# Post-norm transformer pair on eight cores: the FFN's last output block by token halves, value projection behind it, query and key units alternating

## The diff under test

The FFN's last output block is computed in two halves of 256 tokens, the first half normalised while the second is multiplied. Behind it, still in the FFN's program, eight of the sixteen value tiles (two of four units) are projected. Query and key units alternate instead of standing one kind after the other; each group is read back between the later units, and scores of the first heads are computed inside the projections. The low parts of all weight units are made by GpSimd instead of VectorE. The layout in DRAM keeps four heads side by side. The other eight value tiles come in thirds from just before the head loop, and the output projection's pieces move to earlier heads. The sums that are computed stay the same. The diff, cut to its core:

```diff
-    take_of = {last_unit(j) + 4: j for j in range(KT)}
+    take_of = {last_unit(j) + 4: j for j in range(KT - 2)}
     TURNED_EARLY = 6
+    LAST_J = KT - 1
+    EARLY_VALUES = [(0, 0), (1, 0), (0, 1), (1, 1), (0, 2), (0, 3), (1, 2), (1, 3)]
...
-                sp.wait_ge(weights.w_lo, UNITS)
-                sp.dma_start(stage[:].rearrange("p (u n) -> p u n", u=2), next_weight[0:2].rearrange("u p n -> p u n")).then_inc(staged, 16)
-                sp.wait_ge(staged, 16)
+                for u in range(2):
+                    sp.wait_ge(weights.w_lo, UNITS - 1 + u)
+                    units.load(sp, u)
+                for u in range(2, 4):
+                    units.load(sp, u)
...
+                act.wait_ge(tail_ready, 1)
+                a.copy(yT[:, LAST_J - 1, :], ps[:, 1, :]).then_inc(y_taken, 1)
+                act.wait_ge(weights.scaled, UNITS)
+                units.split_hi(act, 0)
+                take_last(0)
+                units.split_hi(act, 1)
+                ln.scalar(act, 0, 0, x1[:, 0, :])
+                take_last(1)
+                tile_hi(0)
+                tile_hi(1)
+                take_value(0)
+                ln.scalar(act, 1, 2, x1[:, 2, :])
+                take_value(1)
+                tile_hi(2)
+                take_value(2)
+                tile_hi(3)
+                for m in range(3, 6):
+                    take_value(m)
+                act.wait_ge(value_done, 6)
+                units.split_hi(act, 2)
+                for m in range(6, 8):
+                    take_value(m)
...
+                add(LAST_J - 1)
+                add_last(0)
+                ln.vector(dve, 0, 0, *tiles[0:2], begun=True)
+                ln.on_vector(dve, 0, 1, tiles[1])
+                add_last(1)
+                tile_lo(0)
+                tile_lo(1)
+                ln.vector(dve, 1, 2, *tiles[2:4], begun=True)
+                ln.on_vector(dve, 1, 3, tiles[3])
+                tile_lo(2)
+                tile_lo(3)
...
+                units.split_lo(pool, 0)
+                pool.wait_ge(tail_ready, 3)
+                units.split_lo(pool, 1)
+                units.split_lo(pool, 2)
...
+                def last_products(h, chunks):
+                    for c in chunks:
+                        u, k = divmod(LAST_J * CH + c, KT)
+                        u += UP_UNITS
+                        if h == 0 and k == 0:
+                            pe.wait_ge(weights.w_lo, u + 1)
+                        if c == 0:
+                            pe.wait_ge(y_taken, LAST_J - 1 + h)
+                        for wa, wb in PASSES:
+                            mm = nc.tensor.matmul(ps[:, h, 0:OWN], w[:, u % weights.W_SLOTS, wa, k * P:(k + 1) * P],
+                                                  inter[:, wb, c, h * OWN:(h + 1) * OWN], start=(c == 0 and (wa, wb) == PASSES[0]),
+                                                  stop=(c == CH - 1 and (wa, wb) == PASSES[-1]))
+                    return mm
...
+                def value(m):
+                    g, t = EARLY_VALUES[m]
+                    if m < 2:
+                        pe.wait_ge(units.lo, 2 * m + 2)
                     else:
-                        pe.wait_ge(ln.x_ready, t + 1)
-                    if n >= 3:
-                        pe.wait_ge(x2_lo, n - 2)
+                        pe.wait_ge(value_taken, m - 1)
+                    pe.wait_ge(x2_lo, t + 1)
                     for kt in range(KT):
-                        m = nc.tensor.transpose(turned_tile(n)[:, kt, :], x1[:, t, kt * P:(kt + 1) * P], ident[:])
-                    m.then_inc(x2_turned, 1)
+                        for wa, wb in PASSES:
+                            mm = nc.tensor.matmul(ps[:, m % 2, 0:OWN], xT[:, wa, kt, t * P:(t + 1) * P],
+                                                  units.w[:, g, wb, kt].rearrange("p a i -> p (a i)"),
+                                                  start=(kt == 0 and (wa, wb) == PASSES[0]),
+                                                  stop=(kt == KT - 1 and (wa, wb) == PASSES[-1]))
+                    mm.then_inc(value_done, 1)
...
+                in_first = KT - split_k
+                last_products(0, range(in_first))
+                pe.wait_ge(weights.scaled, UNITS)
+                for j in range(TURNED_EARLY):
+                    turn(j)
+                last_products(0, range(in_first, in_first + KT))
+                turn(LAST_J - 1)
+                last_products(0, range(in_first + KT, CH)).then_inc(tail_ready, 1)
+                last_products(1, range(4))
+                turn_last(0)
+                last_products(1, range(4, CH)).then_inc(tail_ready, 1)
+                turn_last(1)
+                turn_tile(0)
+                turn_tile(1)
+                value(0)
+                value(1)
+                turn_tile(2)
+                value(2)
+                turn_tile(3)
+                for m in range(3, 8):
+                    value(m)
...
+class Projections:
+    FIRST_QK, FIRST_LATE, UNITS = 2, 2 + 2 * QK_GROUPS, 3 * QK_GROUPS
+    def __init__(self, nc, ctx, stage, wide, source):
+        sem = lambda name: ctx.enter_context(nc.semaphore(f"unit_{name}"))
+        self.nc, self.source = nc, source
+        self.raw = stage[:].rearrange("p (s n) -> p s n", s=2)
+        self.w = wide[:].rearrange("p (s c k a i) -> p s c k a i", s=2, c=2, k=KT, a=2)
+        self.loaded = [sem(f"loaded{s}") for s in range(2)]
+        self.hi, self.lo, self.used = sem("hi"), sem("lo"), sem("used")
+    def raw_half(self, u, half):
+        return self.raw[:, (u + 1) % 2, half * KT * P:(half + 1) * KT * P]
+    def w_half(self, u, comp, half):
+        return self.w[:, u % 2, comp, half * KT // 2:(half + 1) * KT // 2].rearrange("p k a i -> p (k a i)")
+    def load(self, sp, u):
+        if u >= 2:
+            sp.wait_ge(self.lo, 2 * (u - 1))
+        sp.dma_start(self.raw[:, (u + 1) % 2, :], self.source[u]).then_inc(self.loaded[u % 2], 16)
+    def split_hi(self, act, u):
+        act.wait_ge(self.loaded[u % 2], 16 * (u // 2 + 1))
+        if u >= 4:
+            act.wait_ge(self.used, u - 3)
+        for half in range(2):
+            self.nc.scalar.copy(self.w_half(u, HI, half), self.raw_half(u, half)).then_inc(self.hi, 1)
+    def split_lo(self, pool, u):
+        for half in range(2):
+            pool.wait_ge(self.hi, 2 * u + half + 1)
+            self.nc.gpsimd.tensor_tensor(self.w_half(u, LO, half), self.raw_half(u, half),
+                                         self.w_half(u, HI, half).bitcast(F32), ALU.subtract).then_inc(self.lo, 1)
...
-                         src[comp, g, first:first + HEADS_PER_LOAD].rearrange("h a j t -> (a j) h t")).then_inc(loaded, 16)
+                         src[comp, g, part_of_group * J:(part_of_group + 1) * J].rearrange("j a h t -> (j a) h t")).then_inc(loaded, 16)
...
-    V_HEADS = (QK_GROUPS - 1) * GROUP
+    V_GROUPS, V_PARTS, V_BEFORE = 2, 3, 5
+    V_HEADS = V_GROUPS * TILES * V_PARTS - V_BEFORE
+    PIECES_AT = V_HEADS + 1
+    SCORES_IN = {(5, 0): 0, (5, 3): 1, (5, 6): 2, (6, 0): 3, (7, 0): 4, (7, 3): 5, (7, 6): 6}
+    O_IN = {21: ((1, (1,), 0),), 22: ((1, (1,), 1),), 23: ((0, (0, 1), 0),), 24: ((0, (0, 1), 1),), 25: ((0, (0, 1), 2),),
+            26: ((0, (0, 1), 3),), 27: ((1, (1,), 2), (1, (1,), 3)), 28: ((0, (0, 1), 4),), 29: ((1, (1,), 4),),
+            31: ((0, (0, 1), 5),)}
...
+                units.load(sp, 4)
+                units.load(sp, 5)
+                group_after = {1: 0, 2: 1, 4: 2, 6: 3}
+                for q in range(QK_UNITS):
+                    dst = k_out if q % 2 else q_out
+                    sp.wait_ge(out_lo, 2 * q + 2)
                     for comp in range(2):
                         for ab in range(2):
-                            sp.dma_start(dst[comp, u % QK_GROUPS, :, ab],
-                                         rows[:, u % 2, comp, ab, 0:tokens(u)].bitcast(F32)).then_inc(stored[u % 2], 16)
-                for s in range(2):
-                    sp.wait_ge(stored[s], QK_UNITS // 2 * 64)
-                for n in range(HEAD_SLOTS):
-                    load_heads(sp, n, q_out, k_out, q_sb, k_sb, maxima.loaded[n])
-                for u in range(QK_UNITS + 2, UNITS):
-                    load_unit(u)
-                for p in range(2):
+                            sp.dma_start(dst[comp, q // 2, :, ab],
+                                         rows[:, q % 2, comp, ab, 0:tokens(q)].bitcast(F32)).then_inc(stored[q % 2], 16)
+                    if FIRST_QK + q + 4 < units.UNITS:
+                        units.load(sp, FIRST_QK + q + 4)
+                    if q in group_after:
+                        load_group(group_after[q])
+                load_group(HEAD_SLOTS - 1)
+                for p in range(STAGES):
                     load_piece(p)
-                load_group(HEAD_SLOTS)
-                load_group(HEAD_SLOTS + 1)
-                for p in range(2, STAGES):
-                    load_piece(p)
```

(129 more changed lines are left out.)

242 lines of the change are left out of this document (94 added, 148 removed).

## The computation

```python
# x: (4, 512, 1024)
x = LN(x + x @ (W * blockmask).T)                       # layer 0 attention: masked linear
x = LN(x + (silu(x @ Wg.T) * (x @ Wu.T)) @ Wd.T)        # layer 0 FFN, 2752 wide, NF4 weights decoded
q, k, v = rotary(x @ wq), rotary(x @ wk), x @ wv        # layer 1 attention, 32 heads of 32, causal
x = LN(x + softmax(mask(q @ k.T / sqrt(32))) @ v @ wo)
w = softmax(sum(q_e * k_e) / sqrt(32))                  # layer 1 FFN: 8 low-rank experts over one linear
x = LN(x + x @ W.T + b + sum_e w_e * (x @ A_e.T) @ B_e.T)
```

## The kernel as it stood

| | |
|---|---|
| median of 3 runs | 808.85 us |
| profiled execution, its own time | 809.69 us |
| span of the core shown | 808.0 us |
| TensorE matmul busy | 684.0 us (85%) |
| VectorE, ScalarE, GpSimd busy | 560.8, 456.6, 354.5 us |
| granted TensorE clock, mean of core 7 | 0.935 |
| DMA queue of the kernel's transfers | 120.87 MB, 53.0% of 16 engines' span |

### Its profile

The page is one execution under the profiler, slowest core; times in us unless marked ns, Lnnn a source line. Parts: engine busy times, 40 slices in busy tenths (PEclk is TensorE's granted clock), DMA queues, the critical chain, the costliest instruction groups (busy, mean ns, idle before and its releaser), DMA issues. The chain is left out here.

```text
span 808.0 us, 9797 instructions; the slowest of 8 cores (795.6 to 808.0 us)
## 1 busy us (share of the span) xinstructions
PE 684.0 (85%) x3662; PEld 564.7 (70%) x3662; DVE 560.8 (69%) x752; ACT 456.6 (57%) x554; POOL 354.5 (44%) x247
## 2 busy tenths in 40 slices
PE   0449959899999999999999967779916999997695
PEld 0338748788888888888888857768805887766684
DVE  2587576499999999889897855947623355457656
ACT  1445556499998998899897504223200543463331
POOL 3258006877777888777665606600000442220110
PEclk9969969999999999999999987889968899999699
DMA  7985123357767767667767322353579451044321
GB/s 208 308 255 164 53 78 105 104 160 206 190 191 192 198 187 194 183 181 204 190 190 177 96 104 92 120 193 110 203 184 258 118 137 36 2 150 134 138 77 52
DMA packets 41170, 123.63 MB, mean 153 GB/s; under 512 B 5249, under 2 KB 10657, under 8 KB 39586
## 3 DMA queue, kind: packets, MB, share of 16 engines
q1 hardware_dynamic: 40482, 120.87, 53.0%
q10 hardware_dynamic: 640, 2.13, 1.0%
HBM read 115.61 MB, written 7.34 MB: 152 GB/s over the span
## 5 line engine op out<-in xcount | busy, mean ns | idle before, releaser
L704 PE MATMUL ffn_ps<-xT,nf_w 128*128 128x512 f32 x1032 | 237.0, 392 | 7.2 <-PEq L337 5.0
L704 PEld LDWEIGHTS ffn_ps<-xT,nf_w 128*128 128x128 f32 x1032 | 195.1, 189 | 48.9 <-issue 8.2
L293 POOL TENSOR_TENSOR nf_w<-stage,nf_w 128x1024 fp32r<-128x1024 f32 x65 | 156.5, 2408 | 5.2
L291 POOL CAST nf_w<-stage 128x1024 fp32r<-128x1024 f32 x65 | 67.6, 1040 | 125.5 <-DVE stage L284 71.6
L721 PE MATMUL ffn_ps<-ffn_inter,nf_w 128*128 128x512 f32 x528 | 120.3, 390 | 0.0
L263 ACT ACTIVATE ffn_ramps<-nf_code 128x1024 f32<-128x1024 int32 x118 | 115.5, 1012 | 0.0
L721 PEld LDWEIGHTS ffn_ps<-ffn_inter,nf_w 128*128 128x128 f32 x528 | 99.0, 188 | 20.8 <-POOL ffn_inter L677 0.3
L272 DVE SCALAR_TENSOR_TENSOR ffn_ramps<-nf_below,ffn_ramps 128x1024 f32<-128x1024 f32 x59 | 72.4, 1226 | 26.5 <-ACT ffn_ramps L263 26.3
L1290 PE MATMUL l_ps<-xT,wide 128*128 128x256 f32 (+1 forms) x384 | 75.3, 363 | 14.1 <-DVE wide L1109 14.1
L263 ACT ACTIVATE stage<-nf_code 128x1024 f32<-128x1024 int32 x65 | 68.5, 1053 | 28.5 <-DMA nf_code<-in_codes 20.3
L1290 PEld LDWEIGHTS l_ps<-xT,wide 128*128 128x128 f32 x384 | 66.1, 214 | 23.1 <-issue 9.4
(11 more groups left out here) (145 smaller groups left out, 890.4 us busy)
## 6 DMA issues: line engine op xcount, KB each, us to landing
nf_code<-in_codes SPq DMA_DIRECT2D x65, 512.0 KB, 5.2
nf_scale<-in_scales SPq DMA_DIRECT2D x130, 256.0 KB, 4.3
stage<-in_qkv_w SPq DMA_DIRECT2D x10, 1024.0 KB, 7.6
l_k<-between_k SPq DMA_DIRECT2D x24, 256.0 KB, 6.7
l_m_raw<-in_attn_mask SPq DMA_DIRECT2D x8, 512.0 KB, 13.8
l_w_raw<-in_attn_w SPq DMA_DIRECT2D x8, 512.0 KB, 11.0
between_k<-o_rows SPq DMA_DIRECT2D x16, 256.0 KB
stage<-in_o_w SPq DMA_DIRECT2D x8, 512.0 KB, 3.4
```

Of the source, the lines that this page charges most:

```text
L291: self.nc.gpsimd.tensor_copy(slot[:, HI, :], self.value(u)).then_inc(self.w_hi, 1)
L293: self.nc.gpsimd.tensor_tensor(slot[:, LO, :], self.value(u), slot[:, HI, :].bitcast(F32), ALU.subtract).then_inc(self.w_lo, 1)
L704: mm = nc.tensor.matmul(ps[:, m, :], w[:, u % weights.W_SLOTS, wa, kt * P:(kt + 1) * P], xT[:, wb, kt, :], start=(kt == 0 and (wa, wb) == ...
```

## Timing with the edit

Run time went down by 3.7%.

The changed kernel takes 0.9632 of the time before, 95% interval 0.9555 to 0.9709: about 779 us against 808.66 us, 30 us less. It stands on three executions of 782.85, 775.64 and 777.09 us; two slow runs of 788.15 and 797.18 us, in each of which two cores side by side had a mean clock of 0.91 to 0.92, are left out. The profiled execution is the one of 782.85 us, on its slowest core, core 1, 781.1 us. Core 7, whose rows stand ahead of the prediction, spans 765.9 us here against 808.0 us. The cores differ more than before (763.7 to 781.1 us), because the granted clock of cores 0 and 1 stayed at 0.81 for most of the head loop. The other two executions do not show this (mean clock of these cores 0.946 to 0.958, here 0.930 and 0.934), so that this trace is some 6 us longer than the other two.

A forecast was written before the change was run, and what follows sets the result against it. TensorE's idle time was taken as what can be won: about 47 us with the clock, and 47 - 2.6 - 7 - 4 - 2 = 31 us, less 1 us for the head loop, leaves 30 us, or 779 us, between 764 and 796 us.

The forecast's parts named there:

- the hole behind the FFN: Where the FFN's last block is added, normalised, turned and split: TensorE busy 7.2 of 20 us, 12.8 us idle.
- 7 us kept for the second half's normalisation and the hand-over: Behind the FFN: normalisation still shows past 6.5 us of value tiles; with first tile's split and layer 1 hand-over, 7 us stay.
- 2.6 us for narrower matmuls: FFN's last block: 66 matmuls of 512 columns at 232 ns become 132 of 256 at 136 ns, costing 2.6 us more.
- 16.8 + 3.7 + about 9 us idle and some clock: Layer 1: idle at key stores and read-back, early unit, late unit with maxima row; lower clock perhaps 5 us around all holes.
- 4 us for late loads: SyncE's single order: a unit load behind a wait for stores before a read-back may come late; 4 us kept.
- 2 us for the row of maxima: Before the first head: the row of maxima on its way still leaves about 2 us of waiting.
- GpSimd's low parts (2.39 us each half of a unit) hide behind a projection of 6.5 us.: Query and key projections: low parts made on GpSimd were to be hidden, with no cost entered in the sum.
- The head loop gets as much shorter while TensorE still bounds it: Head loop: eight value tiles (26 us) move behind the FFN, and the loop shortens by as much while TensorE bounds it.
- 1 us for other engines: Head loop: the shorter loop meets ScalarE's and VectorE's own pace, costing 1 us.
- The other side, six unit loads late by 5 us each, 812 us: Projections: competing DMA takes back the 30 us; head loop waits another 3 us for exponentials; no separate chance given.

## Afterwards

### Why the prediction was right, and in which steps it was not

I predicted 779 us and a win of 30 us from TensorE's idle time; the measured ratio of 0.963 is 779 us. The main cause is shown: the stretch from layer 1's first projection to its first head went from 127.9 to 94.1 us (medians of eight cores), because keys and queries are stored, read back and first scored between the projections. Putting the read-back behind all units brought 13.7 us of it back and the kernel from 0.963 to 0.981 of the time before; putting the four query units ahead of the four key units as well brought another 12.4 us and 0.988. Of these 12.4 us some 3.6 are waits for weights, which alternating long and short units avoids; most of the rest is a later read-back, because in that order VectorE's last outputs stood behind GpSimd's low parts (5.57 us for two instructions instead of 1.42). Splitting the FFN's last block into token halves is the second cause: with the block in one piece the kernel took 0.9725 and the stretch from the FFN's first down product to the first projection 10.3 us more. The cheaper DRAM layout, alone on the kernel before, gave 0.6%. The total came out right by luck in its parts: my sum had 7.8 us too little for the hole behind the FFN, 2.9 us too much for the projections and the read-back, and 6.4 us too much for the head loop.

- **7 us kept for the second half's normalisation and the hand-over, and 2.6 us for narrower matmuls, of the 12.8 us idle behind the FFN.** Missed. That left 3.2 us to be won; 11.0 us were (12.7 us more time for 23.7 us of value tiles). TensorE's waits there were 0.5 + 1.6 + 0.4 + 0.8 = 3.2 us, because the first half is normalised under the second half's products and the second half under 48 value matmuls of 6.0 us. Of the 132 matmuls of 256 columns 114 took 14.4 us on core 7 (3.11 + 4.56 + 6.71, 126 ns each), so all of them cost 1.3 us more than 66 of 512 columns at 232 ns and not 2.6, and the transposes ran at a granted clock of 1.00 instead of 0.81.
- **The read-back and the unit waits, 16.8 + 3.7 + about 9 us idle and some clock, less 4 us for late loads and 2 us for the row of maxima.** Right in mechanism. Of 28.5 us (with the 5 us for the clock) 25.6 were won: the stretch became 33.8 us shorter, of which 60 value matmuls that left it are 8.2 (136 ns each). TensorE's idle time there fell by 18.3 us, and its busy time by 7 us more than these matmuls account for, at a granted clock of 0.94 instead of 0.85; for the clock I had 5 us in all stretches together. On core 7 the waits for weights fell from 14.1 us (5.2 of them right ahead of the first projection, part of the 12.8 us above) to none, those for keys from 15.9 to 1.1 us, and that for the row of maxima from 3.8 us to none, for which I had kept 2. One unit load did come late, 10.3 us from issue to landing against a median of 6.0, but not behind a wait for stores, as I had feared: such waits took SyncE 2.1 us in all, and the DMA share stood at 1.03 while the load was on its way.
- **"GpSimd's low parts (2.39 us each half of a unit) hide behind a projection of 6.5 us."** This is the step that failed. They hide from TensorE, but they hold up VectorE: a join (the addition that ends a rotation) of 512 columns with both inputs in SBUF took 2.78 us beside them and 0.71 us without (1.80 against 0.79 us in the mean of eight), the rotated outputs and the row maxima behind them came late, and TensorE waited 10.7 us for maxima on core 7. With the low parts on VectorE these waits were 7.0 us, the stretch 7.3 us less (shorter on all eight cores), and the kernel took 0.9541 of the time before, 0.9497 to 0.9584, which overlaps the changed kernel's interval. I had costed the engine that does the work, not the one beside it. The Trainium skill, in "SBUF — State Buffer", section "Who interferes with whom", states that a VectorE instruction with two SBUF inputs contends with a GpSimd instruction that reads SBUF. It calls the contention on the port pair that the two share an exclusive lock. The trace agrees: multiplications with one input in PSUM kept their 0.69 us beside GpSimd at work, the joins went to 2.78 us, and GpSimd's own instructions, 2.40 us in the median and 2.84 us at most, against a mean of 2.39 us before, were not stretched like that.
- **"The head loop gets as much shorter while TensorE still bounds it", with 1 us for other engines.** Half right. 132 value matmuls at 136 ns, 18.0 us, left the loop, which became 10.6 us shorter (12.3 to 13.5 us in five variants with this loop). On core 5 it was 16.5 us shorter, so the work does go. Little of the loss is waiting: the waits for maxima before the turns grew from 3.2 to 5.7 us, but TensorE's idle time in the loop rose by only 1.2 us in the median (1.6 to 2.3 in the variants). The rest is the granted clock, 0.92 in the median against 0.96 before, and 0.78 on cores 0 and 1, whose loops took 123.1 and 122.3 us against 110.2 to 116.5 us on the others. My sum had nothing for a lower clock in the loop.
- **The other side, six unit loads late by 5 us each, 812 us.** It did not come: TensorE waited for no low parts inside the projections on core 7, and the late load reached it only through the maxima. Letting rotated outputs pass ahead of two of ScalarE's splits left the stretch at 93.5 us against 94.1 us; one of the two places was not the one where the late load holds the outputs, so how much of the wait hangs on ScalarE's order is not settled.

What else stays open: why the clock in the loop is lower than before also where no core stood at 0.81, and why cores 0 and 1 kept a granted clock of 0.81 through the loop in one execution.

### What to carry to other kernels

Cut a stage's time at fixed instructions and count the matmuls in each piece before and after: only then does work that was moved part from waits that were won, and errors that cancel in the total become visible. When work is moved to an idle engine, look for what the busy neighbour does at that moment and with which operands; here 21.2 us of low parts taken off VectorE made its other work 25.7 us longer. A block that everything waits for is worth cutting in two if its narrower matmuls cost little (1.3 us here) and the second half covers the first half's chain.

### What the hardware showed that I had not expected

VectorE's subtraction or addition of two SBUF tensors of 512 columns lasts as long as the GpSimd instruction it falls behind: 5.55 us for two beside 5.21 us of GpSimd's, 1.42 us for two without, while products with a PSUM input beside the same instructions stay at 0.68 us.

The granted clock did not come back alike on all cores. Both cores below waited about 6 us for maxima between 585 and 605 us; core 7 was back at 1.00 (2.4 GHz) from 605 to 625 us, core 1 still stood at 0.81, between the two levels, at 690 to 710 us, though busy. The first row is core 1, the last two core 7, columns as for the stretches above:

```profile
690.00:710.00 20.00, 20.00 (x198) 14.63 (x197) 11.07 (x13) 7.05 (x15) 2.55 (x4) 0.81 0.07 20
```

```profile
605.00:615.00 10.00, 9.00 (x86) 7.05 (x85) 3.80 (x14) 3.38 (x8) 2.55 (x4) 1.00 0.96 278
615.00:625.00 10.00, 10.00 (x113) 7.42 (x113) 7.02 (x19) 4.22 (x10) 2.55 (x4) 1.00 0.51 122
```

The head loop took 122.3 us on core 1 and 111.9 us on core 7. Core 0 stood at 0.81 like core 1, cores 2 and 3 at 1.00 from 605 to 625 us. This is one execution: in the two others of this kernel behind the ratio the mean clock of cores 0 and 1 was 0.946 to 0.958, so it is not shown to come from the change. No run was made on this.
